# Two norm-result buffers, projection evictions on ScalarE, and another order of the last loads in an attention and feed-forward kernel

## The diff under test

It has three parts. The bf16 buffer h1b of the norm result becomes two, used in turn, each with its own semaphore for the store to HBM. The projections from number n_early on (those beside the first 12 bursts) are evicted by an ACT.Copy on ScalarE instead of by VectorE; ScalarE walks through them and the first 12 exponentials in program order. At the end, the residual loads of the first two blocks (SyncE's queue) wait until all 12 tiles are transposed on TensorE, and the load of the second half of V1 (GpSimd's queue) waits until the last of the three row loads from hb_d has landed.

```diff
+        def evicted(e, n):
+
+            if n < n_early:
+                e.wait_ge(s_pje, n + 1)
+            else:
+                e.wait_ge(s_pjl, n - n_early + 1)
...
-            h1b = sb("h1b", [128, D], BF)
+            h1b = [sb("h1b0", [128, D], BF), sb("h1b1", [128, D], BF)]
...
                 if b < NB - 1:
-                    if k >= 1:
-                        e.wait_ge(s_hbst, 16 * k)
-                    e.tensor_copy(h1b.ap()[:, :], a).then_inc(s_h1b, 1)
+                    if k >= 2:
+                        e.wait_ge(s_hbst[k % 2], 16 * (k // 2))
+                    e.tensor_copy(h1b[k % 2].ap()[:, :], a).then_inc(s_h1b, 1)
...
                     if n >= 4:
-                        e.wait_ge(s_pje, n - 3)
+                        evicted(e, n - 4)
...
+                def projected(t):
+                    n = proj_no[t]
+                    e.wait_ge(s_pj, n + 1)
+                    stored(e, n - NSL)
+                    e.activation(slot[n % NSL], pp[n % 4].ap()[:, 0:512], ACT.Copy,
+                                 scale=QK_SCALE if t[0] == "K" else 1.0).then_inc(s_pjl, 1)
+
+                def exponential(q):
...
+                for t in order:
+                    if t[0] in "KQ" and proj_no[t] >= n_early:
+                        projected(t)
+                    elif t[0] == "B":
+                        exponential(t[1])
+                for q in range(LEAD, NQ):
+                    exponential(q)
+                    m, s = (q - LEAD) // 8, (q - LEAD) % 8
+
+                    turn = 8 * (m % NH) + s - 3
+                    if m >= NH and 0 <= turn < 8:
+                        b, tt = m // NH - 1, turn // 2
+                        rows = slice(b * 512 + tt * 128, b * 512 + (tt + 1) * 128)
+                        if turn % 2 == 0:
+                            e.wait_ge(s_h1b, 4 * b + tt + 1)
+                            e.dma_start(h1_d[rows, :], att.ap()[:, tt * D:(tt + 1) * D]
+                                        ).then_inc(s_h1st, 16)
+                            e.dma_start(hb_d[rows, :], h1b[tt % 2].ap()[:, :]
+                                        ).then_inc(s_hbst[tt % 2], 16)
...
                 for t in order:
-                    if t[0] in "KQ":
+                    if t[0] in "KQ" and proj_no[t] < n_early:
...
-                    e.wait_ge(s_hbst, 64 * (b + 1))
+                    for k in range(2):
+                        e.wait_ge(s_hbst[k], 32 * (b + 1))
...
                 e.wait_ge(s_h1st, 64 * (NB - 1))
+                e.wait_ge(s_htp, 12)
                 load_res(0)
                 load_res(1)
...
                 e.wait_ge(s_attg, 8 * NM)
+                e.wait_ge(s_hrw[NB - 2], 16)
                 e.dma_start(V1b.rearrange("p (rc f) -> p rc f", rc=2),
```

More of the change, by code:

```diff
@@ L113, in stored @@
                 e.wait_ge(s_sw[n % NSL], 16 * ((n - first) // NSL + 1))
+        def evicted(e, n):
[3 more added lines that the diff above has]
+                e.wait_ge(s_pjl, n - n_early + 1)
         def store(e, t):
             n, (kind, i, pr) = proj_no[t], t
-            e.wait_ge(s_pje, n + 1)
+            evicted(e, n)
             if kind == "K":
@@ L135, in build_nc @@
         s_pje = sem("s_pje")
+        s_pjl = sem("s_pjl")
         s_sl = [sem(f"s_sl{i}") for i in range(NSL)]
@@ L171, in build_nc @@
         s_h1st = sem("s_h1st")
-        s_hbst = sem("s_hbst")
+        s_hbst = [sem("s_hbst0"), sem("s_hbst1")]
         s_w = [sem(n) for n in ("s_wU1", "s_wV1a", "s_wV1b", "s_wU2a", "s_wU2b", "s_wU2c",
@@ L349, in att_group @@
                     else:
-                        e.wait_ge(s_pje, NPJ)
+                        evicted(e, NPJ - 1)
                     for JJ in range(NUC):
@@ L570, in store_blocks @@
                     e.dma_start(et_d[half, n % NTT], Et[half].ap()[:, :]).then_inc(s_ts[half], 16)
-                for q in range(NQ):
+                def projected(t):
[5 more added lines that the diff above has]
+                def exponential(q):
                     n, half = q // 2, q % 2
@@ new lines, in scalar_a @@
+                for q in range(LEAD, NQ):
[11 more added lines that the diff above has]
+                                        ).then_inc(s_hbst[tt % 2], 16)
+                        else:
+                            e.wait_ge(s_h1st, 16 * (4 * b + tt + 1))
+                            nxt = slice((b + 1) * 512 + tt * 128, (b + 1) * 512 + (tt + 1) * 128)
+                            e.dma_start(att.ap()[:, tt * D:(tt + 1) * D], x[nxt, :]
+                                        ).then_inc(s_xa[tt], 16)
```

## What the kernel has to compute

```python
def attn(x, Q, K, VO):                      # x [4, 4096, 1024], 16 heads of rank 64
    xq = einsum('btd,hrd->bthr', x, Q)
    xk = einsum('bud,hrd->buhr', x, K)
    scores = einsum('bthr,buhr->bthu', xq, xk) / sqrt(1024)
    p = softmax(scores, axis=3)
    return einsum('bthu,bud,hde->bte', p, x, VO)
def ffn(x, U1, V1, b1, U2, V2, b2):         # 1024 -> 256 -> 4096 -> 256 -> 1024
    H = gelu(x @ U1 @ V1 + b1)
    return H @ U2 @ V2 + b2
x = layernorm(x + attn(x))
x = layernorm(x + ffn(x))
```

## Baseline

| quantity | before |
|---|---|
| time, median of 3 runs (range) | 5357.04 us (5218.01 to 6123.18) |
| profiled execution: time | 5213.36 us |
| profiled execution: span of the slowest core | 5211.8 us |
| spans of the 8 cores | 5198.5 to 5211.8 us |
| TensorE busy | 5092.0 us (98%) |
| VectorE busy | 3531.2 us (68%) |
| ScalarE busy | 1253.8 us (24%) |
| L353, 16384 matmuls (512 groups of 32) | 3636.8 us |
| L331, 2048 matmuls (512 bursts of 4) | 311.6 us |
| ScalarE exponential of 128x2048, L585 | 1.97 us each |
| VectorE maximum of 128x2048, L666 | 2.28 us each |
| VectorE transposition of 128x2048, L658 | 2.31 us each |

### Profiler output for the unedited kernel

One profiled execution on the slowest core, in us unless ns is written; L12 is line 12 of the kernel. 1 busy time (PEld: TensorE's weight loads), 2 busy tenths in 40 slices (PEclk: granted clock), 3 DMA queues, 4 the chain that ended last, 5 costly groups with the idle time before them and its releaser, 6 DMA issues.

```text
span 5211.8 us, 67298 instructions; the slowest of 8 cores (5198.5 to 5211.8 us)
## 1 busy us (share of the span) xinstructions
PE 5092.0 (98%) x24075; PEld 2193.0 (42%) x24448; DVE 3531.2 (68%) x3360; ACT 1253.8 (24%) x1474; POOL 231.2 (4%) x288
## 2 busy tenths in 40 slices
PE   8899999999999999999999999999999999999998
PEld 4344444444434444444434444444444444444443
DVE  2777777777777777777777777777776777777534
ACT  3222222222222222222222222222222222222125
POOL 0100000000000000000000000000000000000022
PEclk9999999999999999999999999999999999999999
DMA  8575566556666666666676566656665665566562
GB/s 148 155 175 150 148 157 152 148 147 156 152 169 157 153 149 146 156 155 146 144 182 152 147 151 156 151 148 150 156 161 158 159 154 147 145 157 155 126 122 81
DMA packets 556517, 784.15 MB, mean 150 GB/s; under 512 B 50112, under 2 KB 463936, under 8 KB 556192
## 3 DMA queue, kind: packets, MB, share of 16 engines
q1 hardware_dynamic: 329648, 337.93, 26.3%
q0 software_dynamic: 147632, 157.71, 21.5%
q10 hardware_dynamic: 78912, 284.20, 14.0%
HBM read 632.83 MB, written 298.84 MB: 179 GB/s over the span
## 4 chain that ended last, share of the span: by engine, by line
PE 94%; DVE 2%; DMA 2%; issue 1%; ACT 1%; POOL 0%; ACTq 0%; SPq 0%; DVEq 0%; POOLq 0%
PE pa L353 67%; PE pv L375 16%; PE ps_sc L331 5%; PE pa L406 1%; PE pv L406 1%; PE pa L506 1%; PE ps_sc L488 1%; DMA hb_d<-h1b 1%; DVE nm L666 1%; ACT Es L585 0%; PE ps_sc L394 0%; DMA vo_sb<-hb_d 0%; DVE Et L658 0%; DMA ET<-k 0%; PE pv L468 0%
## 5 line engine op out<-in xcount | busy, mean ns | idle before, releaser
L353 PE MATMUL pa<-ET,x_tok 128*128 128x512 bf16 x16384 | 3636.8, 380 | 6.6 <-DVE att L695 6.6
L353 PEld LDWEIGHTS pa<-ET,x_tok 128*128 128x128 bf16 x16384 | 1564.7, 98 | 2045.1 <-issue 236.9
L658 DVE STREAM_TRANSPOSE Et<-Es 128x2048 bf16<-128x2048 bf16 x512 | 1183.5, 2312 | 47.3 <-DVE Es L678 45.8
L666 DVE TENSOR_REDUCE nm<-ps_sc 128x1 f32<-128x2048 f32 x512 | 1167.5, 2280 | 2.0 <-PE ps_sc L331 1.8
L585 ACT ACTIVATE Es<-ps_sc,nm 128x2048 bf16<-128x2048 f32 x256 | 503.6, 1967 | 1791.6 <-DVE nm L666 1261.4
L375 PE MATMUL pv<-vo_sb,pT 128*128 128x512 bf16 x3698 | 907.1, 379 | 17.6
L710 DVE CAST pT<-pa 128x512 bf16<-128x512 f32 x512 | 353.5, 690 | 656.3 <-PE pa L353 656.3
L729 DVE SCALAR_TENSOR_TENSOR att<-pv,rz,att 128x512 f32<-128x512 f32 x512 | 384.2, 750 | 555.9 <-PE pv L375 555.8
L375 PEld LDWEIGHTS pv<-vo_sb,pT 128*128 128x128 bf16 x4032 | 394.5, 98 | 475.7
L582 ACT ACTIVATE f<-nm,nM 128x1 f32<-128x1 f32 x256 | 75.6, 295 | 1882.1 <-DMA ET<-et_d 995.5
L585 ACT ACTIVATE Es<-ps_sc,nM 128x2048 bf16<-128x2048 f32 x256 | 498.6, 1948 | 0.0
(11 more groups left out here) (90 smaller groups left out, 951.9 us busy)
## 6 DMA issues: line engine op xcount, KB each, us to landing
et_d<-Et ACTq DMA_DIRECT2D x512, 512.0 KB, 3.1
ET<-et_d SPq DMA_DIRECT2D x2048, 128.0 KB, 3.3
vo_sb<-vo POOLq DMA_DIRECT2D x126, 1024.0 KB, 15.0
xkh<-xk_d SPq DMA_DIRECT2D x128, 256.0 KB, 8.5
x_tok<-x POOLq DMA_DIRECT2D x8, 1024.0 KB, 61.7
xqh<-xq_d SPq DMA_DIRECT2D x128, 64.0 KB, 9.1
h_d<-att ACTq DMA_DIRECT2D x12, 512.0 KB, 6.4
att<-x ACTq DMA_DIRECT2D x12, 512.0 KB, 7.3
```

Source lines behind the costliest of these rows:

```text
L353: mm = e.matmul(pa[gi % 2].ap()[:, 0:512].rearrange("p (ti q) -> p ti q", q=32), x_tok.ap()[:, x0:x0 + 128], et_chunk(m, JJ), start=(JJ == ...
L658: e.transpose(Et[half].ap().rearrange("p (j J q) -> p j J q", j=4, q=32), Es[half].ap().rearrange("p (J j k) -> p j J k", j=4, k=32)).then ...
L666: e.tensor_reduce(st(nm[half], n), ps_sc.ap()[:, :], axis=mybir.AxisListType.X, op=ALU.max, negate=True).then_inc(s_mx, 1)
```

## Measured

The kernel now needs 1.1% less time.

The changed kernel took 5160.56 us in the median of 4 runs (5154.92 to 5452.1). The ratio to the kernel before is 0.9887 (95% interval 0.9858 to 0.9916), so it is about 1.1% faster. Ratios here compare undisturbed executions only, those in which no die had a lower granted clock than usual, while the medians hold the others too; one profile, that of the run with the bf16 store issued first, is for this reason read on cores 4 to 7 alone.

What follows compares the result with a forecast made beforehand. With TensorE busy 98% of the span, the prediction held that only its idle time and slower groups could be won. Terms of 30, 12 and 6 us took 48 us off 5213 us: about 5166 us, range 5145 to 5205.

Steps and rivals of the forecast that it cites:

- three terms: TensorE's waits at the norm buffer, minus 30 us; the first bursts, minus 12 us; the row load at L423, minus 6 us.
- the limit that the forecast named: In the first bursts, the chain burst, maximum, exponential, about 6 us a burst, sets a pace near 12.2 us.
- The buffer, forecast 30 us: At the end of three blocks, two norm buffers remove TensorE's waits, save a few us for norm work: minus 30 us.
- the 34 us: At the norm buffer: some 27 us of waits on the exponential plus some 2.4 us of slow matmuls per block.
- the 8.7 us of the store: At the end of each of three blocks, VectorE stands behind the store of h1b for 8.7 us.
- The first bursts, forecast 12 us: Two bursts and six projections fall from 14.6 to near 12.2 us: 2.4 us for each of five pairs.
- its case for a slower kernel: ScalarE holds evictions behind waits, TensorE starves for PSUM banks in first bursts, late residuals delay the last norm: about 5235 us.
- The end, forecast 6 us: The row load that L423 waits 6.7 us for stops sharing DMA engines with V1's load: minus 6 us.

## Afterwards

### Why the prediction came out as it did

**The main cause.** The second bf16 buffer made most of the gain. With it alone the body, the part of the kernel from the first to the last matmul with x_tok, took 4729.7 us instead of 4763.5 us (mean of the cores), because VectorE no longer waits for the store (34.8 us before) and TensorE no longer waits for the exponential behind it (26.8 us of the body before, none after); with one buffer put back into the changed kernel the body took 4761.7 us again. Moving 39 evictions to ScalarE gave 13.7 us and the new order of the last loads 5.5 us in the changed kernel.

**The total.** The forecast was 48 us off 5213 us, 5166 us. The median was 5160.56 us and lies in the range of 5145 to 5205 us. The change was larger than forecast: 57.7 us by the profiled executions (5213.36 and 5155.71 us). The forecast change of 0.9% lies inside the measured interval of 0.84 to 1.42%. The place of each of the three terms was right; two of them were too small, and in the second the limit that the forecast named was not the one that held.

**The buffer, forecast 30 us: mis-sized.** The forecast added 27 us of TensorE's waits on the exponential and 2.4 us of slow matmuls in each of three blocks to 34 us, and then took some 4 us off for the norm's own VectorE work. The step that failed is this last one, "save a few us for the norm's own VectorE work: minus 30 us": the measured gain of the body is 34.9 us in the mean of the cores. Nothing had to be left for the norm: in the changed kernel normalisation and cast still run ahead of the maximum, the exponential behind them ends 0.96 us before TensorE's next burst, and on the slowest core TensorE is idle for 0.19 us in 4728.00 us. In the mean the 34 us were nearly right, with 39.5 - 12.7 = 26.8 us of waits (12.7 us belong to the first bursts and stay when only the buffer is doubled) and 8.1 us more, of which longer groups of 32 behind the waits make 5.9 us.

On the slowest core, from which the forecast was read, the 34 us were too small as well. Its body took 4768.2 us, and every core of the changed kernel 4728.0 to 4729.1 us: 39 to 40 us. The forecast counted one slow group to a block, and this core has two. After the wait of 2.03 us at 1475.80 us and after that of 6.91 us at 1521.53 us the kernel before shows (length; busy time and count of TensorE, its weight loads, VectorE, ScalarE and GpSimd; TensorE's granted clock, DMA share, GB/s; core 6):

```profile
1476.56:1485.11 8.55, 8.50 (x32) 3.57 (x34) 6.93 (x7) 2.24 (x3) 0.00 (x0) 0.83 1.06 222
...
1522.50:1532.00 9.50, 9.50 (x35) 3.85 (x34) 6.03 (x5) 2.24 (x3) 0.00 (x0) 0.75 0.74 241
```

The granted clock was 0.83 and 0.75, between the two levels as a mean over part at 1.2 and part at 2.4 GHz, and the groups of 32 took 8.51 and 9.39 us instead of 7.01. Over its six stalls this core lost 27.8 us to waits and 9.8 us to longer groups of 32; most of the rest is in the bursts ahead of those groups (1.03 us instead of 0.60 behind each long wait).

The clock did not fall behind every stall. All 24 long waits of the eight cores (4.7 to 8.6 us) were followed by a slow group, but only 6 of the 24 short ones (1.5 to 2.5 us), three of them on core 6. On core 4 a wait as long as the one above was followed by a group at full clock:

```profile
3873.44 0.61 PE L331 MATMUL ps_sc<-xkh,xqh 64*128 64x512 bf16 x4 [2.04 <-ACT Es L585]
3873.98 7.08 PE L353 MATMUL pa<-ET,x_tok 128*128 128x512 bf16 x32
```

```profile
3874.00:3881.10 7.10, 7.10 (x35) 3.23 (x34) 6.22 (x7) 2.24 (x3) 0.00 (x0) 1.00 0.80 106
```

The Trainium skill, "TensorE: Matmul & The Clock Gate", section "The HAM clock gate (the "warmup" mystery)", says that the clock halves when TensorE has been idle. The trace agrees in part: 0.83 and 0.75 stand behind two of the waits, and 1.00 in the same stretch when the buffer was doubled and nothing else, while 1.00 also stands behind the wait of 2.04 us.

**Why the store held VectorE so long.** The forecast took the 8.7 us of the store as given. They are not this store's own: with a 1 MB load of VO issued behind it instead of 10 us ahead of it, VectorE waited 5.19 us instead of 8.51 us in the first block (22.4 instead of 34.8 us over the body, mean of the cores), and the body was 12.5 us shorter, still with one buffer. With one buffer and the bf16 store issued ahead of the f32 store the body was 11.0 us shorter (cores 4 to 7). That order removed the first stall of a block on cores 4, 5 and 7 in the first two of the three blocks and left a wait of 0.6 to 0.9 us in the third; the second stall, behind the VO load, it only shortened. The second buffer makes both lengths irrelevant: in the changed kernel single stores of it take up to 12.3 us to land, and nobody waits. The Trainium skill, "DMA: Bandwidth & Descriptors", section "Issuing engines are not separate DMA queues", says that transfers started by different engines run on the same 16 DMA engines and interleave; the run with the later VO load agrees, since that load came from GpSimd's queue and the store from ScalarE's.

**The first bursts, forecast 12 us: slightly small, by a wrong limit.** The start, from the first burst to the first matmul with x_tok, shortened by 13.7 us. The forecast had two bursts and six projections fall from 14.6 to 12.2 us, a pace set by the chain of burst, maximum and exponential. They take 11.88 us (from the burst at 182.12 us to that at 194.00 us), which is TensorE's own work of 11.7 us and 0.2 us more: TensorE sets the pace, and the chain of maximum and exponential fits inside. ScalarE did hold its evictions behind the transposition that its store waits for, as the forecast feared in its case for a slower kernel; the timeline of the changed kernel (core 1) shows it:

```profile
183.41 0.33 ACTq L579 DMA_DIRECT2D et_d<-Et  x1
183.89 0.60 ACT L585 ACTIVATE att<-pv 128x512 bf16<-128x512 f32 x1 [1.96 <-DVE Et L681]
184.39 1.08 ACT L585 ACTIVATE att<-pa 128x512 bf16<-128x512 f32 x2
...
188.18 0.61 PE L339 MATMUL ps_sc<-xkh,xqh 64*128 64x512 bf16 x4
```

It stood 1.96 us and then evicted three tiles by 185.47 us, and TensorE's waits hold none of a projection on such an eviction: it did not starve. The last projection's eviction does stay behind the last burst: TensorE waited 6.6 us for it before and 6.0 us after.

**The end, forecast 6 us: right in size, its cause half open.** The end, behind the last matmul with x_tok, shortened by 5.5 us in the changed kernel, and by 7.2 us with the new order alone (the difference is not explained); TensorE's wait of 4.7 us (mean of the cores) for the rows of hb_d, the norm results read back from HBM, is gone in both. The residuals that are loaded later were still in time. The forecast named V1's load as what the rows shared the DMA engines with; the residual loads were held back too, and no run tells the two apart.

### What to carry to other kernels

A single buffer whose consumer is a store costs the producer the store's landing, and that depends on what else is in flight: here 3 to 11 us for one 256 KB store. Where an in-order engine feeds the bottleneck, look at that wait by its longest, not by its median, and at every stall of the block, and read from the trace behind which of them the matmuls ran at the lower clock. Before subtracting something for work that "will still be there", read from the timeline how much slack the step has.

### What the runs showed of the hardware that was not expected

- A wait of TensorE of 2.03 us was followed by a granted clock of 0.83 over the next 8.55 us, 1.5 us of slower matmuls on top of 2.03 us of waiting; one of 2.04 us on another core, and one of 3.71 us with the second buffer alone, were followed by a clock of 1.00. The length of the wait alone did not tell which it would be.
- The same 256 KB store took 2.9 us to 11.1 us to land in the kernels with one buffer, and up to 14.3 us with the second buffer alone.
- Evicting a 128x512 tile from PSUM took ScalarE 0.60 us, and VectorE 0.67 us in the kernel before (means beside the first bursts).
